# A fused windowed-attention and spectral-convolution kernel: the projections of q, k and v go ahead of the value matmuls, and the output projection is done one pixel row at a time in 64x64 tiles

## The chip, the cores and the metric

The kernel runs on all 8 cores of one Trainium2 chip. Each core works on its own half of the rows of one of four 512x512 images. The time is the device time of the slowest core, in microseconds (us). The time of a kernel is the median of several executions.

## What is computed

`x` is [4, 512, 512, 64]. Layer 0 is attention within 8x8 windows, layer 1 a convolution of which only 32x17 Fourier modes are kept. Both see a group-normalised input and add their result to it.

```python
x = x + _L0_conv_ref(_gn(x), modulator, w_qkv, b_qkv, w_proj, b_proj)
x = x + _L1_conv_ref(_gn(x), W_real, W_imag)

# _L0_conv_ref: windows of 64 tokens of 64 channels, 4 heads of 16
x = x + modulator[None]
qkv = jnp.einsum('bnc,dc->bnd', x, w_qkv) + b_qkv
attn = jnp.einsum('bhnd,bhmd->bhnm', q, k)
attn = jax.nn.softmax(attn, axis=-1)
out = jnp.einsum('bhnm,bhmd->bhnd', attn, v)
out = jnp.einsum('bnc,dc->bnd', out, w_proj) + b_proj

# _L1_conv_ref: forward transform, mix 32x17 modes, inverse transform
spec = jnp.fft.rfftn(xc, axes=(-2, -1), norm='forward')
conv_modes = jnp.einsum('bimn,mnio->bomn', xs, Wc)
y = jnp.fft.irfftn(conv, s=(h, w), axes=(-2, -1), norm='forward')
```

## The kernel before, in words

There are four passes. `pass1` reads the core's half image for the statistics of the first normalisation. `pass2` does the attention, adds it to x, sums the squares for the second normalisation and takes the forward transform along the width. `pass3` transforms along the height, mixes the modes and prepares the inverse. `pass4` does the inverse transform and adds it. All of the change is in `pass2`.

`pass2` goes over S = 64 strips of 8 pixel rows. A strip has 32 pairs of windows (a pair fills the 128 partitions), and is done in NC = 8 ticks of CH = 4 pairs. Every engine has its own loop over strips `s` and ticks `c`, written out by hand as a function `tick(s, c)`, and the engines meet through counting semaphores (`wait_item(engine, semaphore, s, off, per, n)` waits until item n of strip s + off is done, of `per` items a strip). So the order of work on an engine is the order of the calls in its `tick`, and the stages of a group of four pairs lie in ticks that follow one another:

- `project(s, c)` (TensorE, L414 and L422): q and k of the group (8 matmuls in 64x64 tiles, 128 columns) and v (16 in 64x64 tiles, 32 columns) into the two banks `qkv_banks`. It waits until q of the group before has been moved out (`q_ok`).
- `spread` (ScalarE, L573 and L580): k plus bias to `k_sb`, v to `v_diag` (4 buffers, L580 twice a tick). `mask_k` (GpSimd, L714) writes k per head to `k_heads`. `move_q` (VectorE, L649) moves q to `q_sb`, after `spread`.
- `scores(s, c - 2)` (TensorE, L438), `less_maximum` (VectorE, L622 maximum and L626 subtraction), `turn(s, c - 3)` (TensorE transposes, L454), `exponentials(s, c - 3)` (ScalarE, L550).
- `values(s, c - 4)` (TensorE, L471 the values and L480 the sums of the exponentials) into `value_bank`, `inverse_sums` (ScalarE, L561 and L564) and `normalise` (VectorE, L640), which writes `heads`, the strip's attention output.
- `project_out` (TensorE, L510): four matmuls of a whole 128x128 tile and 128 columns into `out_bank`, for two pixel rows. A strip needs four of these, and they stand in the four ticks c = 5, 6, 7 and 0 after its last group. `w_out` is block diagonal, since a token pair of two windows fills 128 partitions. `residual` (VectorE, L663, 128x512) adds them to `xs`, the strip of x.
- `fold` (GpSimd, L728) takes sums and differences of pixel columns, `width_transform` (TensorE, L496, ticks 2 and 4) writes into the same `out_bank`, and ScalarE moves the modes out (L592). ScalarE squares (L600) and GpSimd adds the squares (L748) in four of the ticks. GpSimd also adds the modulator to the next strip's x (L737, even ticks).

`out_bank` is shared by `project_out` and `width_transform`. TensorE runs in each tick, in this order:

```python
def tick(s, c):
    scores(s, c - 2)
    values(s, c - 4)
    if c in (2, 4):
        width_transform(s, c // 2 - 1)
    project(s, c)
    turn(s, c - 3)
    project_out(s, c)
```

ScalarE's tick is `inverse_sums`, the modes, `spread`, `exponentials`, the square; VectorE's is `move_q(c - 1)`, `normalise(c - 5)`, `residual`, `less_maximum(c - 2)`. SyncE loads one strip of x in both layouts and stores one strip (in the first half of the strips) and its modes, per strip.

## Time and profile before

| | |
|---|---|
| median of 3 executions | 3274.54 us (3208.72 to 3302.44) |
| the profiled execution's own time | 3231.63 us |
| its span, slowest core (core 7) | 3229.8 us; the eight cores 3198.3 to 3229.8 |
| busy share of the span | TensorE 91%, VectorE 67%, ScalarE 58%, GpSimd 46% |
| `pass1` | to about 224 us |
| `pass2` | about 224 to 2845 us |
| `pass3` and `pass4` | the rest, to 3229.8 us |
| mean granted TensorE clock | 0.924 to 0.938 over the cores |

The span runs from the first to the last instruction of a core. PE is TensorE's matmuls, PEld its weight loads (these overlap), DVE VectorE, ACT ScalarE, POOL GpSimd. In a timeline row the first number is the start in us from the span's start, the second the time from the start of the first to the end of the last of the instructions merged in the row. Matmuls overlap at their ends, so what one group costs TensorE is read from the start of its row to the start of the next row. An fp32 matmul counts as two instructions in the profile (16 matmuls of `scores` are x32), except the transposes. PEclk is the granted clock as a share of full speed.

### The profile page before, as it was taken

What the parts mean: (1) busy time and instruction counts of PE and PEld (TensorE: products, weight loads), DVE (VectorE), ACT (ScalarE), POOL (GpSimd) and SP (SyncE); (2) the same over time, 40 slices, a digit from 0 to 9 for tenths busy, and PEclk for the clock granted to TensorE, in tenths of its full rate; (3) what the DMA queues carried; (4) which work ended last, traced back from release to release, by engine and by line L of the source; (5) the groups of instructions that cost most, each with busy time, mean ns of one, the idle gap of its engine ahead of it and who ended that gap; (6) DMA issues with size and microseconds to landing.
All of it is one profiled execution on the core that took longest, in us unless ns stands there. A gap on an engine that the chain in (4) does not pass through costs nothing. (4 is left out here: it accounts for less than half of the span.)

```text
span 3229.8 us, 160669 instructions; the slowest of 8 cores (3198.3 to 3229.8 us)
## 1 busy us (share of the span) xinstructions
PE 2940.3 (91%) x71806; PEld 2231.2 (69%) x71806; DVE 2171.5 (67%) x2664; ACT 1861.7 (58%) x4083; POOL 1477.0 (46%) x2052
## 2 busy tenths in 40 slices
PE   8868999999999999999999999999999999943889
PEld 1127777777787777777777777777888788722443
DVE  8966777776777777777767777777667766612454
ACT  5645666666666666666666666666656656601120
POOL 0003555555655555555555555555555555410000
PEclk9989999999999999999999999999889988966665
DMA  9972222222222222222211111111111111073778
GB/s 313 335 234 76 87 91 86 84 83 84 84 84 84 84 83 84 84 83 84 71 58 57 60 56 65 62 58 58 54 47 57 57 57 44 5 202 125 263 254 283
DMA packets 80300, 340.71 MB, mean 105 GB/s; under 512 B 28540, under 2 KB 38332, under 8 KB 42752
## 3 DMA queue, kind: packets, MB, share of 16 engines
q1 hardware_dynamic: 79616, 330.43, 30.2%
q8 instruction: 571, 9.36, 1.1%
q14 instruction: 113, 0.93, 0.1%
HBM read 258.55 MB, written 71.57 MB: 102 GB/s over the span
## 5 line engine op out<-in xcount | busy, mean ns | idle before, releaser
L714 POOL TENSOR_SCALAR k_heads<-k_sb,head_mask 128x256 f32<-128x256 f32 x1024 | 476.9, 478 | 807.8 <-ACT k_sb L573 807.7
L622 DVE TENSOR_REDUCE peak<-score_banks 128x16 f32<-128x1024 f32 x512 | 626.9, 1224 | 143.4 <-PE score_banks L438 126.2
L626 DVE TENSOR_TENSOR shifted<-score_banks,peak 128x1024 f32<-128x1024 f32 x512 | 626.8, 1224 | 17.6
L649 DVE TENSOR_SCALAR q_sb<-qkv_banks,b_q 128x256 f32<-128x256 f32 x512 | 247.8, 484 | 580.1 <-ACT v_diag L580 580.1
L438 PE MATMUL score_banks<-k_heads,q_sb 32*64 32x128 f32 x16384 | 580.8, 278 | 5.2 <-issue 4.2
L561 ACT ACTIVATE log_sum<-value_bank 128x256 f32<-128x256 f32 x512 | 196.6, 384 | 669.0 <-PE value_bank L480 669.0
L454 PE MATMUL turn_bank<-ident,shifted 128*128 128x128 f32 x4096 | 572.5, 284 | 8.5 <-issue 4.6
L550 ACT ACTIVATE probs<-turn_bank 128x512 f32<-128x512 f32 x1024 | 556.1, 594 | 16.4 <-PE turn_bank L454 4.0
L438 PEld LDWEIGHTS score_banks<-k_heads,q_sb 32*64 32x64 f32 x16384 | 453.1, 134 | 82.6 <-issue 51.5
L454 PEld LDWEIGHTS turn_bank<-ident,shifted 128*128 128x128 f32 x4096 | 447.7, 143 | 32.6 <-issue 8.2
L728 POOL TENSOR_TENSOR folded<-xs 128x256 f32<-128x256 f32 x512 | 362.8, 730 | 159.6 <-DVE xs L663 159.6
L737 POOL TENSOR_TENSOR xt<-xt,mod_cur 128x512 f32<-128x512 f32 x256 | 326.9, 1277 | 236.7 <-DMA xt<-in_x_t 236.7
L471 PE MATMUL value_bank<-probs,v_diag 128*32 128x64 f32 x16384 | 341.8, 224 | 70.8 <-ACT probs L550 66.2
L748 POOL TENSOR_TENSOR sum_sq<-sum_sq,sq 128x512 f32<-128x512 f32 x256 | 326.5, 1275 | 161.2 <-ACT sq L600 160.6
L580 ACT ACTIVATE v_diag<-qkv_banks 64x256 f32<-64x256 f32 x1024 | 380.6, 372 | 6.1
L471 PEld LDWEIGHTS value_bank<-probs,v_diag 128*32 128x32 f32 x16384 | 257.0, 111 | 176.5 <-ACT probs L550 126.4
L414 PE MATMUL qkv_banks<-xt,w_qk 64*64 64x128 f32 x8192 | 351.1, 287 | 21.6 <-POOL xt L737 18.3
L414 PEld LDWEIGHTS qkv_banks<-xt,w_qk 64*64 64x64 f32 x8192 | 223.8, 135 | 210.9 <-issue 209.1
L573 ACT ACTIVATE k_sb<-qkv_banks,b_in 128x256 f32<-128x256 f32 x512 | 243.0, 475 | 194.4 <-PE qkv_banks L422 194.4
L422 PE MATMUL qkv_banks<-w_v,xt 64*64 64x32 f32 x16384 | 328.3, 217 | 19.2 <-issue 19.2
L422 PEld LDWEIGHTS qkv_banks<-w_v,xt 64*64 64x64 f32 x16384 | 324.9, 137 | 20.5 <-issue 20.5
L480 PE MATMUL value_bank<-probs,ones_diag 128*32 128x256 f32 x4096 | 323.3, 386 | 1.0 <-issue 1.0
(122 smaller groups left out, 2757.1 us busy)
## 6 DMA issues: line engine op xcount, KB each, us to landing
p_x<-in_x SPq DMA_DIRECT2D x64, 1024.0 KB, 7.7
xt<-in_x_t SPq DMA_DIRECT2D x64, 1024.0 KB, 5.0
xs<-in_x SPq DMA_DIRECT2D x64, 1024.0 KB, 5.3
x<-xs SPq DMA_DIRECT2D x32, 1024.0 KB, 4.6
p_x<-x SPq DMA_DIRECT2D x32, 1024.0 KB, 9.7
out<-p_x SPq DMA_DIRECT2D x32, 1024.0 KB, 8.8
wt<-in_w_mix SPq DMA_DIRECT2D x8, 2176.0 KB, 30.1
y<-width_modes SPq DMA_DIRECT2D x128, 18.0 KB
```

The costliest lines, as they stand in the source:

```text
L414: nc.tensor.matmul(qkv_banks[to:to + 64, o:o + P], w_qk[rows, i, 64 * ab:64 * ab + 64], tok[rows, odd::2, :], start=True, stop=True)
L422: last = nc.tensor.matmul(qkv_banks[to:to + 64, o:o + 2 * HD], tok[rows, pair, :], w_v[rows, h].rearrange("p g k -> p (g k)"), start=True, ...
L438: last = nc.tensor.matmul(score_banks[64 * half:64 * half + 64, o:o + P], q_sb[rows, t % 4, pair % 2, pair // 2, :], k_heads[rows, t % 4, ...
L454: last = nc.tensor.transpose(turn_bank[u][:, o:o + P], shifted[:, t % 2, g, UP * u + j].rearrange("p h n -> p (h n)"), ident[:])
L471: nc.tensor.matmul(value_bank[o:o + 32, pair * N:pair * N + N], v_diag[:, t % 4, 2 * pair + g, ab].rearrange("p h k -> p (h k)"), probs[:, ...
L550: nc.scalar.activation(probs[:, t % 2, UP * u:UP * u + UP].rearrange("p a g h n -> p (a g h n)"), turn_bank[u][:], ACT.Exp)\
L580: last = nc.scalar.activation(dst, src if h == 0 else src[:, ::-1], ACT.Copy)
L622: nc.vector.tensor_reduce(peak[:, t % 2, :], rows, axis=AX.X, op=ALU.max).then_inc(peak_ok, 1)
L626: nc.vector.tensor_tensor(shifted[:, t % 2].rearrange("p g w h n -> p (g w h) n"), rows, peak[:, t % 2, :].unsqueeze(2).to_broadcast([P, C ...
L714: last = nc.gpsimd.tensor_scalar(k_heads[:, c % 4, :, :, h, :].rearrange("p o w n -> p (o w) n"), k_sb[:, c % 2].rearrange("p o w n -> p ( ...
L728: last = nc.gpsimd.tensor_tensor(folded[:, eo, rows].rearrange("p r i c -> p (r i) c"), side(0), side(1), op)
L737: nc.gpsimd.tensor_tensor(part, part, mod_cur[:].unsqueeze(1).to_broadcast([P, WG, N]), ALU.add)\
```

## The change

- TensorE's tick is now `scores(c - 2)`, `project_out`, `project(c)`, `values(c - 4)`, `width_transform` (ticks 1 and 5), `turn(c - 3)`.
- `project_out` runs in all eight ticks and does one pixel row: 8 matmuls in 64x64 tiles with 64 columns. Each takes a diagonal block of `w_out`, and the results go to the last 128 columns of each of the two q, k, v banks, which were free. Since they share banks with q, k and v, `project_out` also waits for `q_ok` of the group before. `out_bank` becomes `y_bank` and holds only the width transform and the last sums.
- For that, the second half of the groups of a strip (`swap`) puts its values in the other half of the partitions.
- `residual` is now done in all eight ticks and adds one pixel row (128x256). It stands first in VectorE's tick, `move_q(c)` and `normalise(c - 4)` stand behind `less_maximum(c - 2)`. `ended` gives the first four rows of a strip to ticks 4 to 7 and the last four to ticks 0 to 3 of the next strip.
- ScalarE does `spread` before `inverse_sums`. The four squares of a strip, and `fold`, are in the even ticks (`folding`), the additions of squares in the odd ones.
- `v_diag` has 8 buffers where it had 4, and `spread` waits for the values of seven groups before, not three.
- The store of a strip waits for eight rows of `residual`, which end some three ticks later in the strip.

```diff
@@ pass2
-        v_diag = sb("v_diag", [P, 4, CH * 2, 2, 2, HD])
+        v_diag = sb("v_diag", [P, NC, CH * 2, 2, 2, HD])
...
-            return (-2, c - 5) if c >= 5 else (-3, c + 3)
+            return (-2, c - 4) if c >= 4 else (-3, c + 4)
+
+        def folding(c):
+
+            return (-2, 0) if c == 6 else (-3, c // 2 + 1)
@@ TensorE, values
+                swap = t % NC // (NC // 2)
...
-                            o = 64 * ab + 32 * g
+                            o = 64 * (ab ^ swap) + 32 * g
@@ TensorE, project_out
-                off, g = ended(c)
-                if g >= NG or not live(s, off):
+                off, r = ended(c)
+                if not live(s, off):
                     return

                 wait_item(pe, heads_ok, s, off, NC, NC)
-                wait_item(pe, x1_ok, s, off, NG, g)
-                wait_item(pe, y_ok, s, off - 1, 2, 2)
-                for i in range(GRP):
-                    tok = heads[:, (s + off) % 2, GRP * g + i].rearrange("p w j -> p (w j)")
-                    last = nc.tensor.matmul(out_bank[:, i * P:(i + 1) * P], tok, w_out[:], start=True, stop=True)
+                wait_item(pe, x1_ok, s, off, PS, r)
+                if live(s, -1, c - 1):
+                    wait_item(pe, q_ok, s, -1, NC, c)
+                for i in range(2):
+                    tok = heads[:, (s + off) % 2, 2 * r + i].rearrange("p w j -> p (w j)")
+                    for side in range(2):
+                        for half in range(2):
+                            rows, to = slice(64 * half, 64 * half + 64), slice(64 * side, 64 * side + 64)
+                            o = 512 * (half ^ side) + 3 * P + C * i
+                            last = nc.tensor.matmul(qkv_banks[to, o:o + C], tok[rows, to], w_out[rows, rows],
+                                                    start=True, stop=True)
                 last.then_inc(out_ps, 1)
@@ TensorE, tick
                 scores(s, c - 2)
+                project_out(s, c)
+                project(s, c)
                 values(s, c - 4)
-                if c in (2, 4):
-                    width_transform(s, c // 2 - 1)
-                project(s, c)
+                if c in (1, 5):
+                    width_transform(s, c // 4)
                 turn(s, c - 3)
-                project_out(s, c)
@@ ScalarE, spread and tick
-                wait_item(act, value_ps, s, -1, NC, t - 3)
+                wait_item(act, value_ps, s, -1, NC, t - 7)
...
+                if c % 2 == 0:
+                    square(s, c)
+                spread(s, c)
                 inverse_sums(s, c - 4)
-                if c in (2, 4) and live(s, -3):
...
-                spread(s, c)
+                if c in (1, 5):
+                    move_modes(s, c // 4)
                 exponentials(s, c - 3)
@@ VectorE, residual and tick
-                row = xs[:, slot, 2 * g:2 * g + 2].rearrange("p r i a c -> p (r i a c)")
-                nc.vector.tensor_tensor(row, out_bank[:], row, ALU.add).then_inc(x1_ok, 1)
+                row = xs[:, slot, r].rearrange("p i a c -> p a i c")
+                nc.vector.tensor_tensor(row, halves(3 * P, 4 * P).rearrange("p a (i c) -> p a i c", i=2), row, ALU.add)\
+                    .then_inc(x1_ok, 1)
...
-                move_q(s, c - 1)
-                normalise(s, c - 5)
                 if c == 0:
                     residual(s - 1, NC - 1)
                 else:
                     residual(s, c - 1)
                 less_maximum(s, c - 2)
+                move_q(s, c)
+                normalise(s, c - 4)
@@ GpSimd, tick
+                if c % 2 == 0:
+                    add_modulator(s, c)
+                    fold(s, c)
+                else:
+                    add_square(s, c)
                 mask_k(s, c)
```

In the steady part of `pass2`, TensorE's instructions of one tick with an output projection and of the next one up to its values stood so before (L510 the output projection, L414 and L422 q, k and v, L471 and L480 the values):

```order
L438 MATMUL score_banks<-k_heads,q_sb 64x128 x16
L471 MATMUL value_bank<-probs,v_diag 32x64 x16
L480 MATMUL value_bank<-probs,ones_diag 32x256 x4
L414 MATMUL qkv_banks<-xt,w_qk 64x128 x8
L422 MATMUL qkv_banks<-w_v,xt 64x32 x16
L454 MATMUL turn_bank<-ident,shifted 128x128 x8
L510 MATMUL out_bank<-w_out,heads 128x128 x4
L438 MATMUL score_banks<-k_heads,q_sb 64x128 x16
L471 MATMUL value_bank<-probs,v_diag 32x64 x16
```

The same place in the changed kernel, and the tick after it, which has a width transform (L448 is now the scores, L525 the output projection, L424 and L432 q, k and v, L482 and L491 the values, L506 the width transform, L464 the transposes):

```order
L448 MATMUL score_banks<-k_heads,q_sb 64x128 x16
L525 MATMUL qkv_banks<-w_out,heads 64x64 x8
L424 MATMUL qkv_banks<-xt,w_qk 64x128 x8
L432 MATMUL qkv_banks<-w_v,xt 64x32 x16
L482 MATMUL value_bank<-probs,v_diag 32x64 x16
L491 MATMUL value_bank<-probs,ones_diag 32x256 x4
L506 MATMUL y_bank<-folded,fwd_w 32x128 x8
L464 MATMUL turn_bank<-ident,shifted 128x128 x8
L448 MATMUL score_banks<-k_heads,q_sb 64x128 x16
L525 MATMUL qkv_banks<-w_out,heads 64x64 x8
```

The output projection moved from the end of four ticks to behind the scores of all eight, with 8 matmuls of 64 columns in place of 4 of 128, and q, k and v come ahead of the values.

On VectorE, in the ticks with an output projection, before (L649 moves q, L640 writes `heads`, L663 is the residual):

```order
L649 TENSOR_SCALAR q_sb<-qkv_banks,b_q 128x256
L640 TENSOR_TENSOR heads<-value_bank,inv_sum 128x4x16x4
L663 TENSOR_TENSOR xs<-out_bank,xs 128x512
L622 TENSOR_REDUCE peak<-score_banks 128x16
L626 TENSOR_TENSOR shifted<-score_banks,peak 128x1024
```

And now, in every tick (L687 is the residual, L646 and L650 maximum and subtraction, L673 moves q, L664 writes `heads`):

```order
L687 TENSOR_TENSOR xs<-qkv_banks,xs 128x2x2x64
L646 TENSOR_REDUCE peak<-score_banks 128x16
L650 TENSOR_TENSOR shifted<-score_banks,peak 128x1024
L673 TENSOR_SCALAR q_sb<-qkv_banks,b_q 128x256
L664 TENSOR_TENSOR heads<-value_bank,inv_sum 128x4x16x4
```

The cyclic order of the five is the same; what moved is which group each one works on (q of this tick's group, heads of one tick's newer group), and the residual is half as large and in twice as many ticks.

## Rows read from the trace of the kernel before

**Rows 1.** The page: busy time by engine, and the granted clock in 40 slices.

```profile
PE 2940.3 (91%) x71806; PEld 2231.2 (69%) x71806; DVE 2171.5 (67%) x2664; ACT 1861.7 (58%) x4083; POOL 1477.0 (46%) x2052
...
PEclk9989999999999999999999999999889988966665
```

**Rows 2.** Timeline of TensorE, one tick with an output projection.

```profile
2059.77 1.10 PE L438 MATMUL score_banks<-k_heads,q_sb 32*64 32x128 f32 x32
2060.80 0.65 PE L471 MATMUL value_bank<-probs,v_diag 128*32 128x64 f32 x32
2061.28 0.61 PE L480 MATMUL value_bank<-probs,ones_diag 128*32 128x256 f32 x8
2061.82 0.67 PE L414 MATMUL qkv_banks<-xt,w_qk 64*64 64x128 f32 x16
2062.31 0.62 PE L422 MATMUL qkv_banks<-w_v,xt 64*64 64x32 f32 x32
2062.86 1.09 PE L454 MATMUL turn_bank<-ident,shifted 128*128 128x128 f32 x8
2063.79 1.06 PE L510 MATMUL out_bank<-w_out,heads 128*128 128x128 f32 x8
2064.77 1.10 PE L438 MATMUL score_banks<-k_heads,q_sb 32*64 32x128 f32 x32
```

**Rows 3.** The same timeline, a tick without one but with a width transform.

```profile
2040.09 1.10 PE L438 MATMUL score_banks<-k_heads,q_sb 32*64 32x128 f32 x32
2041.50 0.65 PE L471 MATMUL value_bank<-probs,v_diag 128*32 128x64 f32 x32 [0.30 <-ACT probs L550]
2041.97 0.61 PE L480 MATMUL value_bank<-probs,ones_diag 128*32 128x256 f32 x8
2042.40 0.62 PE L496 MATMUL out_bank<-folded,fwd_w 128*32 128x128 f32 x16
2042.95 0.67 PE L414 MATMUL qkv_banks<-xt,w_qk 64*64 64x128 f32 x16
...
2043.98 1.09 PE L454 MATMUL turn_bank<-ident,shifted 128*128 128x128 f32 x8
2045.01 1.10 PE L438 MATMUL score_banks<-k_heads,q_sb 32*64 32x128 f32 x32
```

**Rows 4.** Timeline of TensorE, scores eight ticks apart, at full and at lower clock.

```profile
2035.99 1.10 PE L438 MATMUL score_banks<-k_heads,q_sb 32*64 32x128 f32 x32
...
2074.77 1.10 PE L438 MATMUL score_banks<-k_heads,q_sb 32*64 32x128 f32 x32
...
2359.57 1.29 PE L438 MATMUL score_banks<-k_heads,q_sb 32*64 32x128 f32 x32
...
2397.54 1.29 PE L438 MATMUL score_banks<-k_heads,q_sb 32*64 32x128 f32 x32
2403.42 1.29 PE L438 MATMUL score_banks<-k_heads,q_sb 32*64 32x128 f32 x32
```

**Rows 5.** Windows on core 7: PE, PEld, DVE, ACT, POOL busy, then PEclk, DMA.

```profile
2000.00:2250.00 250.00, 236.90 (x6856) 196.40 (x6856) 179.26 (x226) 166.70 (x392) 145.53 (x201) 1.00 0.17 56
2310.00:2450.00 140.00, 140.00 (x3512) 116.31 (x3508) 92.82 (x116) 82.87 (x195) 73.68 (x103) 0.82 0.17 55
```

**Rows 6.** Timeline of VectorE in the ticks at 2055 to 2062 us.

```profile
2056.83 1.22 DVE L626 TENSOR_TENSOR shifted<-score_banks,peak 128x1024 f32<-128x1024 f32 x1
...
2059.16 0.48 DVE L649 TENSOR_SCALAR q_sb<-qkv_banks,b_q 128x256 f32<-128x256 f32 x1 [1.10 <-ACT v_diag L580]
2059.56 0.42 DVE L640 TENSOR_TENSOR heads<-value_bank,inv_sum 128x256 f32<-128x256 f32 x1
...
2059.89 0.68 DVE L663 TENSOR_TENSOR xs<-out_bank,xs 128x512 f32<-128x512 f32 x1
```

**Rows 7.** Timeline of VectorE at the start of `pass2`.

```profile
224.54 1.76 DVE L675 MEMSET v_diag<- 128x2048 f32 x1 [1.00 <-PEq L127]
...
231.63 0.20 DVE L680 MEMSET ones_diag<- 64x16 f32 x2 [5.28 <-DMA w_out<-in_w_out]
```

More of the change, by code:

```diff
@@ L495, in width_transform @@
                             rows = slice(4 * half + 2 * r, 4 * half + 2 * r + 2)
-                            last = nc.tensor.matmul(out_bank[o:o + 32, 0:2 * C], fwd_w[:, eo, a, :], folded[:, eo, rows, a, :],
+                            last = nc.tensor.matmul(y_bank[o:o + 32, 0:2 * C], fwd_w[:, eo, a, :], folded[:, eo, rows, a, :],
                                                     start=(a == 0), stop=(a == 1))
@@ L534, in _ @@
             for k in range(GRP):
-                last = nc.tensor.matmul(out_bank[:, 0:1], sum_sq[:, k * P:(k + 1) * P], ones[:],
+                last = nc.tensor.matmul(y_bank[:, 0:1], sum_sq[:, k * P:(k + 1) * P], ones[:],
                                         start=(k == 0), stop=(k == GRP - 1))
@@ L571, in spread @@
                 wait_item(act, kh_ok, s, -1, NC, t - 1)
[L572 to L573 removed]
+                nc.scalar.activation(k_sb[:, t % 2].rearrange("p o w n -> p o (w n)"), halves(P, 2 * P), ACT.Identity,
                                      bias=b_in[:, 1:2]).then_inc(k_ok, 1)
[L575 removed]
+                wait_item(act, value_ps, s, -1, NC, t - 7)
@@ L576, in spread @@
                 for h in range(2):
                     rows = slice(64 * h, 64 * h + 64)
-                    src = part(2 * P, 3 * P)[rows].rearrange("p b (m k) -> p b m k", k=HD)
-                    dst = v_diag[rows, t % 4, :, :, h, :].rearrange("p m a k -> p a m k")
+                    src = halves(2 * P, 3 * P)[rows].rearrange("p b (m k) -> p b m k", k=HD)
+                    dst = v_diag[rows, t % NC, :, :, h, :].rearrange("p m a k -> p a m k")
                     last = nc.scalar.activation(dst, src if h == 0 else src[:, ::-1], ACT.Copy)
@@ L581, in spread, with square @@
                 last.then_inc(vd_ok, 1)
+            def square(s, c):
+                off, g = folding(c)
+                if not live(s, off):
+                    return
+                wait_item(act, x1_ok, s, off, PS, 2 * g + 2)
+                wait_item(act, sum_ok, s, off, NG, g - 1)
+                nc.scalar.activation(sq[:, g % 2, :], xs[:, (s + off) % RING, 2 * g:2 * g + 2].rearrange("p r i a c -> p (r i a c)"),
+                                     ACT.Square).then_inc(sq_ok, 1)
@@ L583, in tick, with move_modes @@
+            def move_modes(s, half):
+                if not live(s, -3):
+                    return
+                wait_item(act, y_ps, s, -3, 2, half + 1)
+                slot = (s - 3) % 2
+                if half == 0 and s >= 5:
+                    act.wait_ge(y_stored[slot], (s - 3) // 2 * 64)
+                nc.scalar.activation(width_modes[:, slot, half], y_bank[:, 0:2 * C], ACT.Copy).then_inc(y_ok, 1)
             def tick(s, c):
+                if c % 2 == 0:
+                    square(s, c)
+                spread(s, c)
@@ L584, in tick @@
                 inverse_sums(s, c - 4)
-                if c in (2, 4) and live(s, -3):
-                    half = c // 2 - 1
-                    wait_item(act, y_ps, s, -3, 2, half + 1)
-                    slot = (s - 3) % 2
-                    if half == 0 and s >= 5:
-                        act.wait_ge(y_stored[slot], (s - 3) // 2 * 64)
-                    nc.scalar.activation(width_modes[:, slot, half], out_bank[:, 0:2 * C], ACT.Copy).then_inc(y_ok, 1)
-                spread(s, c)
-                exponentials(s, c - 3)
```

68 lines of the change are left out of this document (31 added, 37 removed).

## The prediction

> **What bounds the kernel now.** I read the page first, then the timeline of TensorE tick by tick, the windows for the clock, and VectorE's timeline for the room around it. The page shows TensorE at 91% and VectorE next at 67% [rows 1]. `pass2` takes about 2600 of the 3230 us, so a strip of it, repeated 64 times, is what counts. The change touches no other pass.
>
> The timeline shows two kinds of tick. In one with an output projection, TensorE goes from group to group without a gap [rows 2]. From start to start its groups cost: scores 1.03 us, values 0.48, sums 0.54, q and k 0.49, v 0.55, transposes 0.93, output projection 0.98. The sum is 5.00 us; such a tick is bound by TensorE's own work. In a tick without one, the values wait, the last to arrive being the exponentials of ScalarE [rows 3]: between the start of the scores and that of the values lie 1.41 us, not 1.03, so 0.38 us go idle. That is a loop through two engines: q, k and v stand behind the values, ScalarE spreads k and v, only then does it take the exponentials, and the next values wait for these. Such a tick takes 4.92 us with a width transform and 4.92 - (42.95 - 42.40) + 0.11 = 4.48 without one. (The sums cost 0.43 ahead of the transform and 0.54 ahead of q and k, hence the 0.11.)
>
> Eight ticks together are 2074.77 - 2035.99 = 38.78 us at full clock [rows 4]. At the lower granted clock of 0.81 they are 2403.42 - 2359.57 = 43.85 us, and a tick of pure TensorE work goes from 5.00 to 5.88 us, a factor of 1.176. In this execution core 7 ran so in two stretches, four of the 40 slices of 80.7 us together [rows 1], about 323 us; one of them is the second window [rows 5], where PE is busy all the time. 323 / 43.85 = 7.4 strips lost 5.07 us each, 37 us.
>
> **The output projection.** Removed: four groups of 0.98 us a strip, 3.92 us. Added: eight groups of 8 matmuls in 64x64 tiles with 64 columns. No such group is in the trace. Two are near. The v group has the same 64x64 weights out of token data, 16 matmuls of 32 columns in 0.55 us, 34 ns each [rows 2]; half of it is 0.27 us. The q and k group has as many matmuls as the new one, but 128 columns, in 0.49 us. If the columns alone set the time, half of that would be 0.25; if columns didn't matter and the issue did, the v group says 0.27; the whole of 0.49 is the upper end. The new group can't cost less than nothing, and 0.25 is the lower end, since half the columns is the least that this work can be. I take 0.27, as the v group has the same weights and shorter streams and still costs 34 ns a matmul, so that weights and issue, not columns, set it.
>
> The Trainium skill (TensorEngine Tiling (Array Packing), Instruction Overhead) speaks against small tiles: every matmul has about 60 cycles of overhead, and few columns cost as much as 60. An estimate from that page at 2.4 GHz is 25 ns for each of the 16 instructions of the new group, so 0.40 us. The v group has 32 instructions in 0.55 us, 17 ns each, below that figure; the row decides, and the page's price is kept as a rival.
>
> **The order on TensorE.** With q, k and v ahead of the values, the exponentials of a group have until after scores, output projection, q, k and v of the next tick. Exponentials start when transposes and `spread` are done, at the latest some 0.1 us after the transposes end, and take 1.09 us; the next values start 1.03 + 0.27 + 0.49 + 0.55 = 2.34 us after the scores, so about 1.1 us is spare. I cost that wait at nothing, and the 0.38 us go in the four ticks that had them. What is late next is nothing but TensorE's work. A tick is then: scores 1.03, output projection 0.27, q and k 0.49, v 0.55, values 0.48, sums 0.54, and transposes 1.03. The transposes have 1.03, not 0.93, since scores follow them: 2045.01 - 2043.98 [rows 3]. Sum 4.39 us. A width transform adds 0.55 less the 0.11 which the sums save ahead of it, 0.44, twice a strip. A strip: 8 x 4.39 + 2 x 0.44 = 36.0 us. It saves 38.78 - 36.0 = 2.78 us, and over 64 strips 178 us.
>
> **The waits added.** `project_out` now waits for `q_ok` of the group before. Behind it in TensorE's queue are q, k and v, which had that wait already, and then values and transposes. The move of q comes after VectorE's maximum and subtraction of the same tick: scores 1.10, 0.07 of latency, 1.26 + 1.22 + 0.48 [rows 2, 6] ends at 4.1 us of the tick, and the output projection of the next stands at 4.39 + 1.03 = 5.4 us. 1.3 us are spare. It also waits for the residual of the row before, which VectorE does at the head of its tick, behind `heads`. Heads need values, logarithm and exponential: values and sums end at 3.4, the two functions at 4.4 (0.42 each), heads at 4.8, the residual at 5.2; the maximum starts at 5.5 anyway, since the scores end then, and the output projection at 5.4. So it is near, 0.2 us, but covered. If the residual cost as much as its old form with twice the elements, 0.68 us instead of the 0.41 of `heads` with the same 256 elements [rows 6], 0.2 or 0.3 us of it would show in no more than the ticks where VectorE is late, under 0.1 us a tick or 50 us in all; below, it can't gain, as it isn't on the path.
>
> **The other engines.** VectorE's tick: 1.22 + 1.22 + 0.48 + 0.42 + 0.41 = 3.75 us of 4.39 [rows 6], 4.02 with the dear residual. ScalarE and GpSimd have the same work in 36.0 us as in 38.78: their shares of the full-clock window, 67% and 58% [rows 5], become 72% and 63%. Squares, folds and additions of squares are moved, not added. SyncE stores a strip about three ticks later, and the load behind it in its queue is needed almost two strips later; DMA is at 0.17 [rows 5]. Cost: nothing. The larger `v_diag` takes twice 1.76 us to clear, but VectorE waits 5.28 us for constants behind it [rows 7]: nothing. The last strip's projections drain in smaller steps, which may give back a few us; I leave it out.
>
> **The sum.** Own time 3231.6 - 178 = 3054; the low clock now costs 6.3 us a strip (36.0 x 0.176) where it cost 5.07, so with the same share of the work at 0.81 (7.4 strips) 9 us more: 3063 us. Without any low clock it is 3231.6 - 37 - 178 = 3017. The median of the runs shown, 3274.5, is 43 us above the profiled execution. If that is low clock as well, it lost 80 us of at most 64 x 5.07 = 324, a share of 0.25. In the changed kernel a share f costs 64 x 6.3 x f = 405 f. With f = 0.23 the time is 3017 + 93 = 3110 us, which I forecast.
>
> **The rivals.**
>
> *A dearer output projection.* For it: no such group is in the trace, and there are twice as many changes to 64x64 tiles beside it. At the page's 0.40, 512 ticks cost 0.13 us more each, 67 us: about 3177. At the 0.49 of q and k it is 113 us: 3223. Against it: 17 ns an instruction in the v group.
>
> *More of the low clock.* The granted clock fell in the stretches in which PE had no gap, on a kernel which is more or less without gaps now; the change takes away the last ones and packs the same work into 7% less time. At f = 0.6 the time is 3260, within 2% of before.
>
> *The low clock throughout, the slower side.* The same mechanism held for the whole of `pass2`: 3017 + 405 = 3422 us. It is slower than before by over 2% from f = 0.80 on (3340 us). For it: PE was busy in 140.00 of 140.00 us at 0.82 [rows 5], and eight cores do this at once. Against it: the page shows 1.0 in most of `pass2`, at 95% busy, and two separate stretches which ended by themselves. The Trainium skill (TensorE: Matmul & The Clock Gate, Seeing it yourself) says that a limiter takes a whole die to 13/16 of the clock when several of its cores run dense matmuls, and holds it as long as the load lasts; by that rule the time would be the 3422. The trace agrees on the level, 0.81, and not on its lasting.
>
> *VectorE becomes the bound.* If reading two banks with the residual, beside ScalarE's reads, made VectorE's tick 4.6 us instead of 3.75, 0.2 us x 512 would give back 108 us: 3218. For it: only 0.2 us of room at the residual. Against: 0.6 us of room in the tick.
>
> **How the numbers follow.** Chances: the forecast 0.70, the dearer projection 0.12, more low clock 0.07, low clock throughout 0.06, VectorE 0.05. About 2%, 65 us, is what a measurement of this kernel can tell from no change: faster is below 3209, slower above 3340. The forecast is faster (its own range 3025 to 3200, f from 0.02 to 0.45), of the dearer projection and VectorE some half: 0.70 + 0.06 + 0.03 = 0.79. Same: 0.06 + 0.07 + 0.02 = 0.15, slower 0.06. The range goes down to 3025 and up to 3250, to hold the projection at 0.49 and part of the greater low clock.
>
> **What would show it.** In the changed profile: the new group's row starts 0.27 us ahead of q and k; scores lie 4.39 us apart, 4.83 in ticks 1 and 5, and 36.0 in eight; no wait of the values for the exponentials; TensorE above 95% in `pass2`; VectorE's residual near 0.41 us. I am wrong if the output projection takes 0.4 us or more, if it or the scores wait for VectorE, or if the granted clock is 0.81 in more than half of `pass2`.

## The result and the profile after

| | before | after |
|---|---|---|
| median of 4 executions | 3241.63 us (3208.55 to 3302.44) | 3284.13 us (3277.84 to 3361.07) |
| profiled execution's own time | 3231.63 us | 3285.68 us |
| busy share of TensorE, VectorE | 91%, 67% | 88%, 67% |
| mean granted TensorE clock | 0.924 to 0.938 | 0.913 to 0.939 |

The ratio is 1.023 (95% interval 1.020 to 1.026). It compares only the undisturbed executions (3208.6 and 3208.7 us before, 3277.8 to 3285.7 us after), as others of both kernels took some per cent longer, in the changed kernel with the cores of one die at a lower granted clock, and so it is above the ratio of the medians, 1.013. The changed kernel is slower by some 2%, where 3110 us and faster were forecast. The page of the changed kernel, first its span, busy times and granted clock, then the row of its queues for the queue that brings instructions:

```profile
span 3283.9 us, 173469 instructions; the slowest of 8 cores (3255.7 to 3283.9 us)
...
PE 2905.6 (88%) x77950; PEld 2156.0 (66%) x77950; DVE 2215.9 (67%) x2920; ACT 1815.6 (55%) x4083; POOL 1473.1 (45%) x2052
...
PEclk9979999999999999999999999999999988866565
...
q8 instruction: 620, 10.16, 1.3%
```

Against [rows 1], PE is busy 35 us less, with 6144 more matmul records, in a span 54 us longer. The clock in these 40 slices looks as before; what they round away comes below. So TensorE does less work and idles more. The timeline of TensorE, core 4, shows a steady tick, the next with a width transform, and further on a stall:

```profile
2235.27 1.10 PE L448 MATMUL score_banks<-k_heads,q_sb 32*64 32x128 f32 x32
2236.30 0.46 PE L525 MATMUL qkv_banks<-w_out,heads 64*64 64x64 f32 x16
2236.58 0.62 PE L424 MATMUL qkv_banks<-xt,w_qk 64*64 64x128 f32 x16
2237.02 0.62 PE L432 MATMUL qkv_banks<-w_v,xt 64*64 64x32 f32 x32
2237.57 0.65 PE L482 MATMUL value_bank<-probs,v_diag 128*32 128x64 f32 x32
2238.04 0.61 PE L491 MATMUL value_bank<-probs,ones_diag 128*32 128x256 f32 x8
2238.58 1.09 PE L464 MATMUL turn_bank<-ident,shifted 128*128 128x128 f32 x8
2239.61 1.10 PE L448 MATMUL score_banks<-k_heads,q_sb 32*64 32x128 f32 x32
...
2244.38 1.10 PE L448 MATMUL score_banks<-k_heads,q_sb 32*64 32x128 f32 x32
...
2256.08 0.59 PE L491 MATMUL value_bank<-probs,ones_diag 128*32 128x256 f32 x2
2258.51 0.63 PE L491 MATMUL value_bank<-probs,ones_diag 128*32 128x256 f32 x6 [1.84 <-issue]
```

Where nothing stalls, the tick is what was predicted: 4.34 us (forecast 4.39), 4.77 with the width transform (4.83), the output projection's group 0.28 (0.27), and no wait for exponentials, which [rows 3] had. But the sums' group at 2256.08 stops after one matmul and goes on after 1.84 us of idle time. "issue" says that it waited for nothing that the profile shows. The waits of the matmuls by line, from 500 to 2500 us (total, times, longest), have such stalls on every line:

```profile
PE value_bank L482 <- issue: 39.2, 39, 3.3
PE qkv_banks L432 <- issue: 30.8, 38, 2.6
PE value_bank L491 <- issue: 28.4, 22, 4.2
PE score_banks L448 <- issue: 25.7, 24, 2.3
PE turn_bank L464 <- issue: 17.1, 18, 2.7
```

The same view of the kernel before was led by the wait for exponentials, 0.3 us each; "issue" was small:

```profile
PE value_bank L471 <- ACT probs L550: 52.7, 176, 0.3
PE qkv_banks L422 <- issue: 16.6, 16, 2.5
...
PE turn_bank L454 <- issue: 4.6, 7, 1.6
```

Which instruction stalls is the clue. I numbered TensorE's instructions in each trace (158787 in the changed kernel, 146243 before) and took the gaps between starts, in the stretch from 300 to 2600 us after its first instruction. In the changed kernel all 149 gaps above 0.62 us lie at one place in every 256 instructions (number 187), and before all 39. The queue q8 made 620 transfers, and 158787/256 is 620; before 571, and 146243/256 is 571. Each is 16384 bytes, 256 instructions of 64 bytes. So TensorE's instructions arrive in blocks of 256, and the stall is at the seam. Some seams of core 4, worked out from the trace's instruction and DMA records (us):

```
last start, next start, gap    transfer of a block, start and end
2249.23  2249.32  0.09         2246.65  2247.61
2253.23  2253.32  0.09         2250.89  2251.87
2256.29  2258.51  2.22         2256.07  2256.95
2281.96  2283.11  1.16         2280.57  2281.92
2295.94  2297.88  1.93         2295.39  2296.29
```

A transfer itself takes about 1 us. It ends 2.6 us (median) after the seam before, and a stalled TensorE resumes some 1.37 us (1.2 to 1.6) after that end: a round of about 3.95 us for each 256 instructions. This is a middle value and no fixed bound: one block in six of the changed kernel was through in less than 3.9 us, and where TensorE stalled for over 0.62 us the transfer had come late and the seams lay 4.93 us apart (medians). In the same stretch, TensorE's own work on a block (without the gap at the seam) is 3.88 us on average in the changed kernel, shorter than the round, and was 4.51 us before, longer. The gaps at the seams are 266 us there, and were 61. The other cores show the same: 211 to 269 us in the changed kernel, 53 to 67 before.

That is nearly the whole result. Ticks run 2569 us before and 2629 after. Taken at the share of that stretch (61.3/2300 and 265.8/2300), the seams are 68 us and 304 us of them. The rest, TensorE's work, is 2501 and 2325 us: 176 us less, where the forecast had 178. The seams give back 236. The net, +60 us, stands beside +54 in the own times.

The agreement of 176 with 178 is partly luck. By the rows above a steady strip is 8 x 4.34 + 2 x 0.43 = 35.6 us, not 36.0, which is 205 us less over 64 strips and not 178. Part of that was lost again, as a long stall can cost more than its own time: behind some of them the granted clock fell to half, 1.2 GHz. The timeline of core 4 at a stall, then the windows right behind it and after, with the granted clock as 0.50 and 1.00:

```profile
1956.18 0.62 PE L424 MATMUL qkv_banks<-xt,w_qk 64*64 64x128 f32 x14
1959.55 0.32 PE L424 MATMUL qkv_banks<-xt,w_qk 64*64 64x128 f32 x1 [2.75 <-issue]
...
1960.56 1.08 PE L482 MATMUL value_bank<-probs,v_diag 128*32 128x64 f32 x32
1961.41 1.08 PE L491 MATMUL value_bank<-probs,ones_diag 128*32 128x256 f32 x8
...
1966.66 0.66 PE L482 MATMUL value_bank<-probs,v_diag 128*32 128x64 f32 x32
1967.13 0.62 PE L491 MATMUL value_bank<-probs,ones_diag 128*32 128x256 f32 x8
```

```profile
1960.10:1963.40 3.30, 3.30 (x74) 2.36 (x67) 0.48 (x1) 1.91 (x5) 2.04 (x3) 0.50 0.02 5
1964.00:1968.00 4.00, 4.00 (x143) 3.21 (x142) 2.61 (x4) 2.76 (x7) 1.93 (x4) 1.00 0.11 22
```

The values cost 0.85 us there and 0.47 a tick later. In the stretch of 2300 us core 4 ran so 22 times, each time within 5 us of a gap of 1.75 us or more, 75 us together; in the kernel before core 7 did so twice, 7 us. An estimate from 0.85 and 0.47 is that the 75 us lost 34.

The Trainium skill (Runtime: NRT & Kernel Launch, Instruction fetch mechanics) says that an engine's instruction memory is refilled in blocks of 256 instructions, 16 KiB, the next one fetched while the current one runs, and that the cost of crossing a block's end is "mostly hidden". The trace agrees on the block. "Mostly hidden" fits the kernel before, with 61 us of stalls in 2300, and not the changed one, with 266.

At the low clock the work of a block is longer, and there the stalls go. The windows of core 4 show PE busy 92% at full clock and 98% at 0.81:

```profile
2000.00:2250.00 250.00, 231.24 (x7360) 187.75 (x7363) 181.48 (x250) 160.59 (x388) 143.82 (x200) 0.99 0.17 56
2650.00:2710.00 60.00, 58.64 (x1648) 47.56 (x1636) 40.91 (x56) 36.12 (x88) 32.53 (x46) 0.81 0.18 58
```

### The profile page after: what moved, and what is told of

The parts are those of the page before. It is cut to its first block and busy times, and to the rows that moved or that the text cites. A ratio compares the mean times of both kernels' runs of the same rounds, so it can differ in the third digit from the quotient of the medians.

```text
span 3283.9 us, 173469 instructions; the slowest of 8 cores (3255.7 to 3283.9 us)
## 1 busy us (share of the span) xinstructions
PE 2905.6 (88%) x77950; PEld 2156.0 (66%) x77950; DVE 2215.9 (67%) x2920; ACT 1815.6 (55%) x4083; POOL 1473.1 (45%) x2052
## 5 line engine op out<-in xcount | busy, mean ns | idle before, releaser
L646 DVE TENSOR_REDUCE peak<-score_banks 128x16 f32<-128x1024 f32 x512 | 627.2, 1225 | 369.9 <-PE score_banks L448 369.8
L650 DVE TENSOR_TENSOR shifted<-score_banks,peak 128x1024 f32<-128x1024 f32 x512 | 627.0, 1225 | 17.6
L448 PE MATMUL score_banks<-k_heads,q_sb 32*64 32x128 f32 x16384 | 596.5, 280 | 32.7 <-issue 30.8
L464 PE MATMUL turn_bank<-ident,shifted 128*128 128x128 f32 x4096 | 581.4, 286 | 27.5 <-issue 24.9
L464 PEld LDWEIGHTS turn_bank<-ident,shifted 128*128 128x128 f32 x4096 | 453.1, 144 | 224.3 <-issue 177.0
L448 PEld LDWEIGHTS score_banks<-k_heads,q_sb 32*64 32x64 f32 x16384 | 461.6, 134 | 130.5 <-issue 129.2
L664 DVE TENSOR_TENSOR heads<-value_bank,inv_sum 128x256 f32<-128x256 f32 x512 | 217.6, 425 | 294.0 <-ACT inv_sum L580 294.0
L482 PE MATMUL value_bank<-probs,v_diag 128*32 128x64 f32 x16384 | 360.6, 226 | 46.3 <-issue 45.5
L432 PE MATMUL qkv_banks<-w_v,xt 64*64 64x32 f32 x16384 | 344.2, 218 | 38.1 <-issue 37.5
L491 PE MATMUL value_bank<-probs,ones_diag 128*32 128x256 f32 x4096 | 343.4, 391 | 28.8 <-issue 28.6
L432 PEld LDWEIGHTS qkv_banks<-w_v,xt 64*64 64x64 f32 x16384 | 336.7, 138 | 44.0 <-issue 43.8
L424 PE MATMUL qkv_banks<-xt,w_qk 64*64 64x128 f32 x8192 | 335.2, 277 | 29.9 <-POOL xt L773 17.7
L673 DVE TENSOR_SCALAR q_sb<-qkv_banks,b_q 128x256 f32<-128x256 f32 x512 | 247.6, 484 | 103.6 <-ACT v_diag L595 100.8
L482 PEld LDWEIGHTS value_bank<-probs,v_diag 128*32 128x32 f32 x16384 | 266.7, 112 | 75.3 <-issue 52.9
```

The source lines that it names most:

```text
L424: nc.tensor.matmul(qkv_banks[to:to + 64, o:o + P], w_qk[rows, i, 64 * ab:64 * ab + 64], tok[rows, odd::2, :], start=True, stop=True)
L432: last = nc.tensor.matmul(qkv_banks[to:to + 64, o:o + 2 * HD], tok[rows, pair, :], w_v[rows, h].rearrange("p g k -> p (g k)"), start=True, ...
L448: last = nc.tensor.matmul(score_banks[64 * half:64 * half + 64, o:o + P], q_sb[rows, t % 4, pair % 2, pair // 2, :], k_heads[rows, t % 4, ...
L464: last = nc.tensor.transpose(turn_bank[u][:, o:o + P], shifted[:, t % 2, g, UP * u + j].rearrange("p h n -> p (h n)"), ident[:])
L482: nc.tensor.matmul(value_bank[o:o + 32, pair * N:pair * N + N], v_diag[:, t % NC, 2 * pair + g, ab].rearrange("p h k -> p (h k)"), probs[: ...
L491: last = nc.tensor.matmul(value_bank[o:o + 32, CH * N:2 * CH * N], ones_diag[:].rearrange("p h k -> p (h k)"), every, start=True, stop=True)
```

## The experiments

The theory is the supply: TensorE can't be faster than its blocks of 256 instructions arrive, so instructions count, not only time. Its rivals are the price of the output projection in small tiles with its column sharing, and the late residual or another wait that the profile files under "issue". In the table the work, the stalls and the time at half the granted clock are from the stretch of 2300 us named above, on the slowest core of each profiled run (e12 to 2500 us only, as its `pass2` ends at 2570). The ratio is to the kernel before on the same chip. e8 has no such numbers, since its granted clock was 0.83 to 0.90 up to 2000 us.

| run | TensorE instructions | work of a block, us | stalls at seams, us | at half clock, us | ratio |
|---|---|---|---|---|---|
| before | 146243 | 4.51 | 61 | 7 | 1 |
| the changed kernel | 158787 | 3.88 | 266 | 75 | 1.023 (1.020 to 1.026) |
| e1_whole_tile | 146499 | 4.48 | 62 | 3 | 0.998 (0.995 to 1.000) |
| e2_half_v | 142435 | 4.09 | 229 | 65 | 0.956 (0.951 to 0.961) |
| e3_half_sums | 158787 | 3.79 | 319 | 133 | 1.019 (1.016 to 1.022) |
| e4_small_loads | 158787 | 3.82 | 196 | 24 | 0.982 (0.977 to 0.987) |
| e5_row_tiles | 150595 | 4.34 | 98 | 24 | 1.008 (1.006 to 1.010) |
| e6_v_four | 134211 | 4.87 | 47 | 31 | 0.984 (0.982 to 0.986) |
| e7_row_tiles_v_four | 126019 | 5.55 | 15 | 0 | 1.030 (1.027 to 1.032) |
| e8_before_v_four | 121667 | | | | 1.030 (1.028 to 1.032) |
| e9_v_eight | 142403 | 4.11 | 180 | 24 | 0.949 (0.946 to 0.951) |
| e10_whole_v_eight | 130115 | 4.84 | 28 | 0 | 0.953 (0.951 to 0.956) |
| e11_early_residual | 158787 | 3.85 | 253 | 51 | 1.014 (1.010 to 1.017) |
| e12_enough_and_half_sums | 130115 | 4.66 | 49 | 10 | 0.927 (0.925 to 0.929) |

**e1_whole_tile**: the changed kernel, with its output projection in whole tiles again, 2 matmuls a tick for 8.

```diff
-                    for side in range(2):
-                        for half in range(2):
...
-                            last = nc.tensor.matmul(qkv_banks[to, o:o + C], tok[rows, to], w_out[rows, rows],
+                    last = nc.tensor.matmul(qkv_banks[:, 512 * i + 3 * P:512 * i + 4 * P], tok, w_out[:],
```

> The changed kernel with its output projection as two whole 128x128 tiles of 128 columns a tick (one in each of the two banks), the values unswapped; all else, the order and the waits included, as in the changed kernel. Theory F (instruction supply): TensorE's stalls stand at every 256th of its instructions, because it uses up a block of 256 in about 3.8 us while the next one takes about 3.95 us to come (2.6 us to the end of its transfer and 1.4 us more). Whole tiles cost 0.2 us more a tick (4.6 us) but take 24 instructions a tick fewer, so that a block lasts 4.3 us: the stalls at block ends fall from 269 us to under 90 us and the time is 3170 to 3210 us, 0.975 to 0.99 of the kernel before. Theory O (the order or the new waits on q and the shared banks cost the time): order and waits are the same, so the time stays at 1.02 or goes up by the 0.2 us a tick, to 1.05.

The timeline of TensorE, core 6:

```profile
1908.91 1.10 PE L448 MATMUL score_banks<-k_heads,q_sb 32*64 32x128 f32 x32
1909.94 0.71 PE L521 MATMUL qkv_banks<-w_out,heads 128*128 128x128 f32 x4
1910.58 0.67 PE L424 MATMUL qkv_banks<-xt,w_qk 64*64 64x128 f32 x16
...
1913.66 1.10 PE L448 MATMUL score_banks<-k_heads,q_sb 32*64 32x128 f32 x32
```

The group costs 0.64 us where the small tiles cost 0.28, and the tick 4.75 where they have 4.34. (q and k behind whole tiles cost 0.49 again.) That is 210 us more work over 512 ticks, and yet this kernel is 2.5% faster than the changed one, with the same order and the same waits. Its stalls are those of before. The time, 0.998, missed the expected 0.975 to 0.99, as a tick of 4.6 us had been taken.

**e2_half_v**: half of the v matmuls left out.

```diff
-                for pair in range(CH):
+                for pair in range(CH if (s, c) == (1, 0) else CH // 2):
```

> The changed kernel, leaving out half of the v projection (8 of 16 matmuls a tick, all but the first group's): 0.27 us of TensorE's work and 32 of its instructions less a tick. Theory F: a block of 256 instructions is used up in 4.0 us as the work goes, so the stalls shrink as well and the gain is 200 us or more, to 0.94 to 0.955 of the kernel before. Theory O, or plainly TensorE's work: the gain is the work, 512 x 0.27 = 139 us, to 0.975 to 0.985.

Half of v is 0.27 us of work a tick, 140 us in all; the time falls by 6.7 points, some 215 us. More is gained than the work taken out, as 10% of the instructions go with it, and so 10% of the seams. The ratio lies just above the range expected. The rest of the kernel still starves at 4.09 us a block.

**e3_half_sums**: the same number of instructions, but less work: the sums' matmuls take 128 columns, not 256.

```diff
-                        every = bass.AP(first.tensor, first.offset, [list(first.ap[0]), [4 * P, 2], [ends, 2], [1, N]])
+                        every = bass.AP(first.tensor, first.offset, [list(first.ap[0]), [4 * P, some], [ends, 2], [1, N]])
```

> The changed kernel with the sums of the exponentials over half of the columns (128 for 256; the other half of the windows keep old sums): as in the run with half of v, 0.25 us of TensorE's work less a tick, but not one instruction less. Theory F: blocks of instructions come no sooner, so nearly all of the 0.25 us turns into longer stalls; the gain is under 40 us, 1.01 to 1.023 of the kernel before. Theory O or plain work: 120 to 139 us less, 0.975 to 0.985.

Hardly anything: 0.4 points, 13 us. In a tick without a stall the sums now cost 0.33 us where they cost 0.55 (core 6):

```profile
2108.02 0.40 PE L492 MATMUL value_bank<-probs,ones_diag 128*32 128x128 f32 x8
2108.35 1.09 PE L464 MATMUL turn_bank<-ident,shifted 128*128 128x128 f32 x8
```

So 0.22 us a tick are taken away, some 110 us over 512 ticks. The stalls rose from 266 to 319, and the time at half clock from 75 to 133 us, which is 26 us more by the estimate above. Most of the work that is taken away between two seams comes back at the seam or just behind it. Two of its waits, 500 to 2500 us, core 6:

```profile
PE qkv_banks L432 <- issue: 41.4, 32, 3.8
PE value_bank L482 <- issue: 40.9, 43, 2.9
```

**e4_small_loads**: only an eighth of each strip of x is loaded in `pass2`; the rest computes on old data.

```diff
-                sp.dma_start(xt[:, strip % XT].rearrange("p w n -> p (w n)"), ext["x_t"][strip]).then_inc(xt_loaded[strip % XT], 16)
+                part = ROW if strip < XT else ROW // 8
+                sp.dma_start(xt[:, strip % XT].rearrange("p w n -> p (w n)")[:, 0:part], ext["x_t"][strip][:, 0:part])\
```

> The changed kernel, loading only an eighth of each strip of x in both layouts after the first few (old data are used for the rest); nothing on TensorE is changed and no engine waits for these loads in the steady part. Theory F: the transfers of instruction blocks stand behind those of the strips; in the changed kernel the mean stall after a block is 1.0 us where over 100 packets are in flight and 0.3 us elsewhere, so the stalls fall by about 100 us, to 0.985 to 0.995 of the kernel before. Theory O or plain work: no change, 1.02.

The blocks are fetched in company. Mean stall at a seam of the changed kernel: 0.97 us where more than 100 packets of other transfers were in flight from 3 us before to 1 us after it (153 seams), 0.32 elsewhere. Without most of these loads, 70 us of stalls went, but three quarters stayed: the supply is short by itself, and the loads make it shorter. The time, 0.982, came out a little below the expected 0.985 to 0.995. The work of a block fell by 1.3% as well, 27 us in the stretch: the time at half clock fell from 75 to 24 us, which by the estimate above is 23 of them.

**e5_row_tiles, e6_v_four, e7_row_tiles_v_four, e8_before_v_four**: fewer instructions by tiles of 64 rows and 128 columns, which take both halves of the output at once: 4 matmuls a tick for the output projection (e5), 4 for v, in place of 16 (e6), both (e7), and v alone on the kernel before (e8).

```diff
+                    for half in range(2):
+                        o = 512 * half + 3 * P + C * i
+                        last = nc.tensor.matmul(qkv_banks[:, o:o + C], tok[rows, :], w_out[rows, rows],
...
+                        last = nc.tensor.matmul(qkv_banks[:, o:o + 4 * HD],
+                                                tok[rows, 2 * two:2 * two + 2, :].rearrange("p w n -> p (w n)"),
+                                                w_v[rows].rearrange("p h g k -> p (h g k)"), start=True, stop=True)
```

> The changed kernel with the output projection in row tiles: 4 matmuls of 64 rows x 128 columns of weights with 64 moving columns a tick, in place of 8 in 64x64 tiles (values unswapped). TensorE's columns are the same, its instructions 16 a tick fewer (286 for 302), a block of 256 then lasts 4.0 us of work. Theory F (instruction supply): stalls at the block ends fall from 266 us to about 200, the time goes to 1.00 to 1.01 of the kernel before. Theory O or plain work: the group costs what it did, 1.02.

> The changed kernel with v projected by 4 matmuls a tick (64 rows x 128 columns of weights, two windows at once, 64 moving columns) in place of 16, and moved out by four copies of ScalarE in place of two: the same result. TensorE has 0.3 us less work and 48 instructions less a tick (254 for 302, a block lasts 4.2 us or more), ScalarE 0.3 us more. Theory F: stalls at block ends under 120 us, time 0.93 to 0.955 of the kernel before. Theory O or plain work: the gain is at most 0.3 us x 512 = 150 us, and less as ScalarE's chain is longer, 0.975 to 1.0.

> Both of these edits on the changed kernel: 238 instructions of TensorE a tick, a block lasts 4.6 us. Theory F: hardly any stalls at block ends, under 60 us as in the kernel before, time 0.92 to 0.95 of it: the change then shows what its order of work is worth. Theory O: 0.975 to 1.0.

> The kernel before with v projected by 4 matmuls a tick, and nothing else: its order, its whole-tile output projection. Theory F: its stalls at block ends (61 us) fall to about 20, the four ticks with an output projection get 0.3 us shorter (77 us), the others, which wait for ScalarE's chain, don't: 0.96 to 0.97. If it is as fast as the run with both edits on the changed kernel, then the order of the change is worth nothing; theory F says 60 to 120 us slower than that one.

The stalls fell in the three on the changed kernel, to 98, 47 and 15 us (about 200, under 120 and under 60 were expected). The time of e5 lay in the range expected; those of e6, e7 and e8 were misses, and e6 lies in the range of its rival, plain work. The timeline of e7, core 3:

```profile
2002.91 0.66 PE L524 MATMUL qkv_banks<-w_out,heads 64*128 64x64 f32 x8
2003.50 0.67 PE L424 MATMUL qkv_banks<-xt,w_qk 64*64 64x128 f32 x16
2004.10 0.66 PE L431 MATMUL qkv_banks<-w_v,xt 64*128 64x64 f32 x8
2004.69 0.65 PE L482 MATMUL value_bank<-probs,v_diag 128*32 128x64 f32 x32
```

Four matmuls in these tiles cost 0.59 us, twice what eight in 64x64 tiles cost: it looks as if the two row tiles ran one after the other. q and k ahead of such a group cost 0.60, not 0.44. So e7 has almost no stalls and is slow by plain work: 4.85 us a tick without a wait. Waits come besides: its weight loads wait for `heads` 119 us between 500 and 2500 us. In e6 v costs 0.59 us where it had 0.55 and q and k 0.55 where they had 0.44, so TensorE's work of a tick grew instead of falling by 0.3 us, and the rival's ground is gone too: it is 3.9 points faster than the changed kernel with more work and 16% fewer instructions. Its output projection waits for `heads`, some 0.4 us each in 146 ticks of 1000 us, which the changed kernel hardly shows (TensorE's weight loads, 1000 to 2000 us):

```profile
PEld qkv_banks L525 <- DVE heads L665: 60.3, 146, 0.7
```

e8 can be read where its granted clock was 1.00 (core 7, 2000 to 2400 us). v and the q and k ahead of it cost 0.59 and 0.60 us there, for 0.55 and 0.49. The values wait 0.6 us for the exponentials (25.3 us, 40 times) where the kernel before had 0.3 (11.4 us and 38 times in 1700 to 2100 us), with ScalarE's four copies of v, for two, ahead of them. Both lengthen the tick.

**e9_v_eight, e10_whole_v_eight**: v in 8 matmuls of 64 columns in 64x64 tiles, four tiles at once, in place of 16 of 32 columns; `residual` behind `less_maximum` for the heads' wait of e6. e10 is the same with e1's output projection. All of the reference's work is done.

```diff
-                        for h in range(2):
...
+                        rows, to = slice(64 * ab, 64 * ab + 64), 64 * (pair % 2)
+                        o = 512 * (ab ^ (pair % 2)) + 2 * P + 4 * HD * (pair // 2)
+                        last = nc.tensor.matmul(qkv_banks[to:to + 64, o:o + 4 * HD], tok[rows, pair, :],
+                                                w_v[rows].rearrange("p h g k -> p (h g k)"), start=True, stop=True)
@@ VectorE, tick
                 less_maximum(s, c - 2)
                 move_q(s, c)
+                residual(s, c)
                 normalise(s, c - 4)
```

> The changed kernel with v projected by 8 matmuls in 64x64 tiles with 64 moving columns (both groups of heads of a window at once) in place of 16 with 32, four copies of ScalarE in place of two, and the residual right behind the move of q, ahead of the heads, on VectorE: the same result. TensorE has 0.27 us less work and 32 instructions less a tick (270 for 302; a block of 256 lasts 4.0 us of work). This is the work and the instruction count of the run that left half of v out. Theory F (instruction supply): the same time as that run, 0.95 to 0.965 of the kernel before, with 200 us or more of stalls still at the block ends. If tiles and chains through ScalarE are what counts, as in the run with v in four matmuls: 0.98 to 1.0.

> The same with the output projection in two whole tiles a tick: 246 instructions a tick, 4.5 us of work, a block lasts 4.75 us. Theory F: stalls at block ends under 60 us, and the 0.27 us of v come out as time, about 512 x 0.27 = 139 us less than the run with whole tiles (0.9975): 0.945 to 0.96. A rival in which ScalarE's four copies are the bound: 0.98 or more.

These are the fastest that compute everything: 3045.5 and 3059.3 us, 5.1% and 4.7% under before. The timeline of e9, core 6:

```profile
2008.30 1.10 PE L447 MATMUL score_banks<-k_heads,q_sb 32*64 32x128 f32 x32
2009.33 0.46 PE L524 MATMUL qkv_banks<-w_out,heads 64*64 64x64 f32 x16
2009.61 0.62 PE L424 MATMUL qkv_banks<-xt,w_qk 64*64 64x128 f32 x16
2010.05 0.41 PE L431 MATMUL qkv_banks<-w_v,xt 64*64 64x64 f32 x16
2010.39 0.65 PE L481 MATMUL value_bank<-probs,v_diag 128*32 128x64 f32 x32
...
2012.43 1.10 PE L447 MATMUL score_banks<-k_heads,q_sb 32*64 32x128 f32 x32
```

v costs 0.34 us (0.55 in the changed kernel) and the tick 4.13. e9's stalls, 180 us, and its time, 0.949, are a little under what was expected (200 us or more, 0.95 to 0.965); e10 is in its range. The windows from 2000 to 2250 us, e9 and then e10:

```profile
2000.00:2250.00 250.00, 239.36 (x7258) 192.21 (x7258) 202.73 (x275) 194.39 (x536) 156.72 (x219) 0.99 0.19 62
```

```profile
2000.00:2250.00 250.00, 248.59 (x6380) 198.60 (x6376) 196.43 (x266) 187.41 (x519) 152.17 (x214) 1.00 0.18 62
```

e10 does 184 us more of output projection than e9 and is 14 us slower: with whole tiles PE is busy 99% of the window, with small ones 96%.

**e11_early_residual**: the changed kernel with only e9's order on VectorE, where `residual` was behind `less_maximum`.

> Control: the changed kernel with nothing but the residual moved right behind the move of q on VectorE. Theory F: instructions and work are the same and no engine waits for the residual, 1.015 to 1.025 of the kernel before. If the loop through the residual and the shared banks held the changed kernel back: under 1.0.

0.9 points, some 30 us, a little more than expected, and the stalls stayed at 253. 13 us of it are shorter stalls, and some 11 less time at half clock by the estimate above, so the place of the residual is a small cost at most, and not the cause.

**e12_enough_and_half_sums**: e3's edit on e10, where the supply is enough.

> The counterpart of the run that halved the columns of the sums: the same edit (128 columns of the sums of the exponentials for 256, the other half of the windows keep old sums; no instruction less), but on the kernel with whole tiles and v in 8 matmuls, whose 246 instructions a tick leave a block 4.8 us of work. Theory F (instruction supply): here TensorE's work is what counts, and most of the 0.25 us a tick comes out, 90 to 128 us less than the 0.953 of that kernel, 0.915 to 0.925 of the kernel before, with stalls at block ends under 70 us. If taking columns away from the sums simply gives nothing, for another reason than the supply: 0.95.

This is the crossed pair that settles it. The same edit, which takes 0.22 us a tick in both (some 110 us), gave 0.4 points of the time of before on the changed kernel (13 us) and gives 2.6 here (84 us, ratios times the 3213 us of before on that chip). That is just short of the expected 90 to 128, which had taken 0.25 us a tick; the stalls rose by 21 us, about what is missing. TensorE's largest stalls by "issue", 500 to 2500 us, are now

```profile
PE y_bank L506 <- issue: 8.3, 6, 3.0
PE score_banks L447 <- issue: 7.8, 12, 1.6
```

## Why the prediction was wrong

- **The output projection.** 0.28 us a group against the 0.27 taken. Right. The Trainium skill (TensorEngine Tiling (Array Packing), Instruction Overhead) puts about 60 cycles on each matmul, an estimate of 25 ns at 2.4 GHz; the trace doesn't agree, with 0.28 us for 16 matmul instructions, 17.5 ns each. The rival of a dearer projection did not occur in its time; its price was in its instructions.
- **The order on TensorE.** Tick 4.34 against 4.39, no wait for exponentials. The mechanism was right. The 0.05 us are q and k, 0.44 us ahead of v where [rows 2] have 0.49. That TensorE's work fell by 176 us against 178 is luck in part: the shorter tick saved 27 us more, and the half clock behind long stalls, which the prediction didn't have, cost about 34.
- **"What is late next is nothing but TensorE's work."** This is the step that failed. Next was the supply of its instructions. Per tick, the four-matmul groups were 16 instructions in half of the ticks, 8 on average; the eight-matmul group is 32 in every tick (a matmul of this type is two weight loads and two matmuls for the engine). So instructions went from some 277 to 302 a tick, up 9%, while their work fell from 4.51 to 3.88 us a block. I costed each edit in time and never in instructions, and the sum carried the stalls of before over unchanged: 61 us in 2300 became 266. None of the signs that I had named for being wrong came in, so they would not have found it; TensorE was to be above 95% busy in `pass2`, and was at 92% in the full-clock window above. The page of before had the 571 transfers of q8, and its waits 2.5 us "issue" stalls that no engine explained; a kernel with 4.51 us for a round of about 3.95 had 0.56 us of room on average, and the forecast tick used it up.
- **The waits added.** Near but covered, as said; e11 puts the residual's place at 0.9% at most. e6 shows that the wait for `heads` does bite once the stalls are gone (0.7 us at most).
- **The other engines.** VectorE 67% again; the residual 415 ns, as its 0.41:

```profile
L687 DVE TENSOR_TENSOR xs<-qkv_banks,xs 128x256 f32<-128x256 f32 x512 | 212.5, 415 | 7.2 <-PE qkv_banks L525 7.2
```

- **The low clock.** Not more of the 0.81: three slices of `pass2` at 8 in the changed kernel's page, where [rows 1] have four. The half clock behind the stalls, 75 us for 7, is a cost that neither the sum nor a rival had. The rival on the slower side named the side, and not the mechanism; the 0.81 for longer didn't come, nor did a bound by VectorE. Its premise, that PE without gaps brings the 0.81, doesn't hold by itself: e1 had PE busy 98% of the stretch of 2300 us and e10 99%, and neither had any 0.81 there in the profiled execution.

## What to carry to other kernels

TensorE had a second budget here beside its time: its instructions per microsecond. Count them for a steady tick before and after a change, above all when a matmul is cut into smaller tiles, and compare the time of a block of 256 with what the stalls at its seams show; when short "issue" stalls stand on all lines alike, fewer and longer instructions are worth more than faster ones (e1: 0.41 us of work added a tick, 2.5% faster). To test for the supply, take work away without taking instructions: if the time hardly moves and the stalls at the seams grow (e3), it is the supply, and the same edit on a kernel with fewer instructions should then pay (e12).

## What was not expected of the hardware

- TensorE's instructions come in blocks of 16384 bytes, with 3.94 us from seam to seam in the changed kernel (median). The mean was longer, 4.38 us, since its stalls were uneven and longer beside the loads of x. How such a block's fetch is started, and why TensorE resumes 1.37 us after the transfer's end, no run tells.
- The stall isn't a sharp threshold: at 4.84 us of work a block 28 us are lost, at 4.51 61, at 4.34 98, at 4.1 180 to 229, at 3.88 266. Work alone doesn't set it: e6 lost 47 us at 4.87, e12 49 at 4.66.
- A stall can cost twice: behind gaps of 1.75 us or more the granted clock fell to 0.50, 22 times in 2300 us of the changed kernel, and not behind each such gap.
- Tiles of 64 rows and 128 columns seem not to overlap: 0.59 us for four matmuls, against 0.28 for eight in 64x64 tiles.
- A group of whole tiles between two groups of 64x64 or smaller costs 0.64 us for two matmuls here, and [rows 2] have 0.98 for four, there behind whole-tile transposes. An estimate from the two is that about 0.3 us of it don't scale with the matmuls.
